# Paired latent heads: weighted sums as three fp32r products, and the X additions moved ahead of the maxima

## The diff under test

The weighted sum `pt` times `v` becomes `mm3` on high and low parts. So `v` and `pt` become fp32r with two parts; ScalarE's copies write the high parts, and VectorE makes the low parts: one 128x512 subtraction in every step for `pt`, and two in each pair for `v`. What waited for ScalarE's copy of `pt` or `v` now waits for VectorE's low part. In VectorE's order a step begins with the low part of `pt`, then comes an addition into `X` where there is one, and then the maximum, which stood in front before.

```diff
-        v = sb("pair_v", [P, NP, 2 * DV])
+        v = sb("pair_v", [P, 2, NP, 2 * DV], F32R)
-        pt = sb("pair_pt", [P, NP, NT])
+        pt = sb("pair_pt", [P, 2, NP, NT], F32R)
...
 # ScalarE
-                        last = act.copy(target(kind, u), bank(f))
+                        last = act.copy(target(kind, u)[:, 0], bank(f))
...
-                            act.copy(pt[:, :, q * P:(q + 1) * P], tb[q % 2][:].rearrange("p (k q) -> p k q", k=NP)).then_inc(s["pt_in"], 1)
+                            act.copy(pt[:, 0, :, q * P:(q + 1) * P], tb[q % 2][:].rearrange("p (k q) -> p k q", k=NP)).then_inc(s["pt_hi"], 1)
...
 # VectorE
-                    if kind in ("qr", "v"):
+                    if kind == "qr":
                         return
                     dve.wait_ge(s["f_hi"], split_place[f] + 1)
                     out, hi = target(kind, u)[:, 1], target(kind, u)[:, 0]
-                    dve.scalar_tensor_tensor(out=out, in0=bank(f), scalar=bias_of(r, kind, u), in1=hi.bitcast(F32),
-                                             op0=ALU.add, op1=ALU.subtract).then_inc(s["f_lo"], 1)
+                    if kind == "v":
+                        last = lo_part(dve, out, bank(f), hi)
+                    else:
+                        last = dve.scalar_tensor_tensor(out=out, in0=bank(f), scalar=bias_of(r, kind, u), in1=hi.bitcast(F32),
+                                                        op0=ALU.add, op1=ALU.subtract)
+                    last.then_inc(s["f_lo"], 1)
...
-                            if more:
-                                maximum(n + NP, q)
+                            dve.wait_ge(s["pt_hi"], n + 1)
+                            lo_part(dve, pt[:, 1, :, q * P:(q + 1) * P], tb[q % 2][:].rearrange("p (k q) -> p k q", k=NP),
+                                    pt[:, 0, :, q * P:(q + 1) * P]).then_inc(s["pt_lo"], 1)
                             at = NP * u + q
                             if r and at in add_at:
                                 tok = add_at[at]
                                 add(r - 1, tok, ob[out_bank[tok]])
+                            if more:
+                                maximum(n + NP, q)
...
 # TensorE, in weighted(r, u, half)
-                    pe.wait_ge(s["pt_in"], NP * h0 + 2 * half + 2)
+                    pe.wait_ge(s["pt_lo"], NP * h0 + 2 * half + 2)
                     if half == 0:
-                        pe.wait_ge(s["f_hi"], split_place["v", 1, r] + 1)
+                        pe.wait_ge(s["f_lo"], split_place["v", 1, r] + 1)
...
-                        done = pe.matmul(ob[0][:, cols], v[:, k, u * DV:(u + 1) * DV], pt[:, k, cols], start=k == 0, stop=k == NP - 1)
+                        done = mm3(pe, ob[0][:, cols], [v[:, h, k, u * DV:(u + 1) * DV] for h in range(2)],
+                                   [pt[:, h, k, cols] for h in range(2)], k == 0, k == NP - 1)
...
 # TensorE, ahead of the transposes of step n
-                                pe.wait_ge(s["pt_in"], n - 1)
+                                pe.wait_ge(s["pt_lo"], n - 1)
```

More of the change, by code:

```diff
@@ L1498, in latent_heads @@
         split_place = {f: n for n, f in enumerate(SPLIT)}
-        low_place = {f: n for n, f in enumerate(f for f in SPLIT if f[0] != "v")}
         slot = lambda r, u: 2 if u else r % 2
@@ L1507, in target @@
             if kind == "v":
-                return v[:, 2 * u:2 * u + 2, :]
+                return v[:, :, 2 * u:2 * u + 2, :]
             return (qn if kind == "qn" else kn)[:, u]
@@ L1825, in fill @@
                             pe.wait_ge(s["qr_in"], before[2] + 1)
-                        elif before[0] == "v":
-                            pe.wait_ge(s["f_hi"], split_place[before] + 1)
                         else:
-                            pe.wait_ge(s["f_lo"], low_place[before] + 1)
+                            pe.wait_ge(s["f_lo"], split_place[before] + 1)
                     piece = "q" if kind[0] == "q" else "kv"
@@ L1848, in scores @@
                     if q == 0:
-                        pe.wait_ge(s["f_lo"], low_place["qn", u, r] + 1)
+                        pe.wait_ge(s["f_lo"], split_place["qn", u, r] + 1)
                         pe.wait_ge(s["qr_dup"], DUP * (r + 1))
@@ L1932, in stage_latent1 @@
         g.s = sems("pair", "c_load a_exp consts q_load q_hi q_lo kv_load kv_hi kv_lo o_load o_hi o_lo rows0 rows1 dbu da scan z y f_ps f_hi f_lo "
-                           "qr_in qr_swap rot1 rot2 rot qr_hi qr_lo qr_dup s_ps nmax exp prec norm_dve norm_act t_ps2 pt_in o_ps ot_hi ot_lo w_ps x_add stats var eps rstd")
+                           "qr_in qr_swap rot1 rot2 rot qr_hi qr_lo qr_dup s_ps nmax exp prec norm_dve norm_act t_ps2 pt_hi pt_lo o_ps ot_hi ot_lo w_ps x_add stats var eps rstd")
         g.raw = {piece: sb(f"pair_raw_{piece}", [P, size]) for piece, (_, size) in W1_PIECES.items()}
```

## What the kernel has to compute

```python
# 16 heads; here they go in 8 pairs; T = 512, DN = DV = 128
scores = jnp.einsum('bhqd,bhkd->bhqk', q_full, k_full) / float(np.sqrt(DN + DR))
attn = jax.nn.softmax(scores, axis=-1)
out = jnp.einsum('bhqk,bhkd->bhqd', attn, v)
out = out.transpose(0, 2, 1, 3).reshape(B, T, H * DV)
return (out @ Wo.T, new_kr_cache)
```

## Baseline

| what | value |
|---|---|
| time, median of 3 runs (lowest to highest) | 780.2 us (779.2 to 783.0) |
| the profiled execution's own time | 779.83 us |
| its span on the slowest core | 778.0 us |
| spans of the eight cores | 768.9 to 778.0 us |
| busy over the whole span: TensorE / VectorE | 599.7 us (77%) / 573.1 us (74%) |
| busy over the whole span: ScalarE / GpSimd | 411.9 us (53%) / 431.7 us (55%) |
| 470 to 680 us: TensorE / VectorE busy | 187.57 / 169.74 of 210 us |
| 470 to 680 us: granted TensorE clock | 0.92 of full speed |

### Profiler output for the unedited kernel

The page is one execution under the profiler, slowest core; times in us unless marked ns, Lnnn a source line. Parts: engine busy times, 40 slices in busy tenths (PEclk is TensorE's granted clock), DMA queues, the critical chain, the costliest instruction groups (busy, mean ns, idle before and its releaser), DMA issues. The chain is left out here.

```text
span 778.0 us, 8600 instructions; the slowest of 8 cores (768.9 to 778.0 us)
## 1 busy us (share of the span) xinstructions
PE 599.7 (77%) x2738; PEld 480.0 (62%) x2738; DVE 573.1 (74%) x851; ACT 411.9 (53%) x732; POOL 431.7 (55%) x382
## 2 busy tenths in 40 slices
PE   4367698557939989875658796989898989898455
PEld 3246587435627868665636685868686868787322
DVE  4993966632999999983825787878787877876665
ACT  4566555355543354414525675667566676666322
POOL 0330655311693667402506998797879696858700
PEclk9757999777978999997878998999898989999959
DMA  8404225345772545324065444544333320301060
GB/s 223 128 28 107 69 75 131 75 128 156 196 269 70 174 129 166 88 80 115 1 84 92 77 80 72 83 71 84 69 83 64 70 74 24 86 23 19 0 223 27
DMA packets 33739, 74.16 MB, mean 95 GB/s; under 512 B 5744, under 2 KB 10992, under 8 KB 33184
## 3 DMA queue, kind: packets, MB, share of 16 engines
q1 hardware_dynamic: 33696, 73.63, 38.4%
HBM read 62.41 MB, written 4.92 MB: 87 GB/s over the span
## 5 line engine op out<-in xcount | busy, mean ns | idle before, releaser
L1760 DVE TENSOR_TENSOR_SCAN scan_state<-scan_da,scan_state 128x512 f32<-128x512 f32 x64 | 97.8, 1529 | 6.3 <-ACT scan_da L1638 4.1
L1576 POOL TENSOR_TENSOR scan_state<-scan_u,scan_rows_b 128x512 f32<-128x512 f32 x64 | 98.5, 1540 | 0.0
L1883 PE MATMUL pair_o<-pair_pt,pair_v 128*128 128x256 f32 x256 | 70.9, 426 | 24.1 <-DVE X L1755 24.1
L1596 POOL TENSOR_TENSOR scan_state<-scan_state,scan_rows_c 128x256 f32<-128x256 f32 x64 | 53.6, 838 | 64.2 <-DVE scan_state L1760 64.2
L1742 DVE TENSOR_REDUCE pair_nmax<-pair_s 128x1 f32<-128x512 f32 x64 | 43.8, 684 | 49.5 <-PE pair_s L1858 49.2
L1883 PEld LDWEIGHTS pair_o<-pair_pt,pair_v 128*128 128x128 f32 x256 | 54.0, 214 | 36.2 <-issue 26.9
L112 POOL TENSOR_TENSOR ffn_wgu<-down_raw,ffn_wgu 128x1024 fp32r<-128x1024 f32 x14 | 38.2, 2726 | 53.4 <-ACT ffn_wgu L960 53.4
L1598 POOL TENSOR_TENSOR scan_y<-scan_y,scan_state 128x256 f32<-128x256 f32 x64 | 53.1, 829 | 5.0
L1667 ACT COPY pair_pt<-pair_t 128x512 f32<-128x512 f32 x64 | 37.6, 588 | 30.0 <-PE pair_t L1900 30.0
L1642 ACT ACTIVATE pair_probs<-pair_s,pair_nmax 128x512 f32<-128x512 f32 x64 | 44.1, 689 | 10.9 <-DVE pair_nmax L1742 10.9
L1638 ACT ACTIVATE scan_da<-scan_dt,scan_a_all 128x512 f32<-128x512 f32 x64 | 46.5, 728 | 1.1 <-DVE scan_state L1760 1.1
(11 more groups left out here) (365 smaller groups left out, 2016.5 us busy)
## 6 DMA issues: line engine op xcount, KB each, us to landing
down_raw<-in_ffn_w SPq DMA_DIRECT2D x24, 352.0 KB, 3.5
ternary_raw<-in_ffn_w SPq DMA_DIRECT2D x24, 352.0 KB, 5.2
down_raw<-in_ffn_w SPq DMA_DIRECT2D x16, 512.0 KB, 6.1
pair_raw_q<-in_pair_w SPq DMA_DIRECT2D x8, 576.0 KB, 4.7
wq_dram<-ternary_quant SPq DMA_DIRECT2D x24, 176.0 KB, 2.5
wq<-wq_dram SPq DMA_DIRECT2D x3, 1408.0 KB, 11.7
ffn_draw<-in_ffn_w SPq DMA_DIRECT2D x16, 256.0 KB, 4.9
pair_raw_o<-in_pair_w SPq DMA_DIRECT2D x8, 512.0 KB, 4.1
```

The source lines that it names most:

```text
L1576: pool.tensor_tensor(st[:, m % 3], g.u[:, ct], rows_b[:, n % NROW], ALU.mult).then_inc(s["dbu"], 1)
L1596: pool.tensor_tensor(own, own, rows_c[:, n % NROW], ALU.mult).then_inc(s["z"], 1)
L1760: dve.tensor_tensor_scan(st[:, n % 3], da[:, n % 2], st[:, n % 3], 0.0, ALU.mult, ALU.add).then_inc(s["scan"], 1)
L1883: done = pe.matmul(ob[0][:, cols], v[:, k, u * DV:(u + 1) * DV], pt[:, k, cols], start=k == 0, stop=k == NP - 1)
```

## Forecast, written ahead of the run

The prediction had VectorE and TensorE take turns setting the pace. The addition ending 1.4 us later, less 0.9 us from TensorE, gave 0.5 us or somewhat more a pair, 4 to 8 us over eight: 785 us, range 774 to 797.

## Measured

Slower: a run takes 1.1% more time than it did.

The changed kernel takes 789.9 us (median of 4 runs, 787.6 to 794.6) against 781.5 us for the kernel before in the runs beside it. The ratio is 1.0114, with a 95% interval of 1.0065 to 1.0163: slower by about 1.1%, or 8.4 us. Ratios here compare fast executions alone, and can differ by up to 0.3% from the quotient of the medians. The profiled execution took 787.6 us, with a span of 785.8 us on its slowest core (776.5 to 785.8 us).

What follows compares the result with a forecast made beforehand.

Steps and rivals of the forecast that it cites:

- VectorE gains 6 us a pair, of which about 2.5 us lie on its chain.: Ten new 128x512 subtractions a pair cost VectorE 6 us; those at steps 2, 3, 6, 7, where it never idles, about 2.5.
- So the addition ends about 1.4 us later.: On VectorE, the addition into X at step 3 of a pair was to end about 1.4 us later than before.
- The addition ahead of the maximum gives 0.6 us back at step 3.: On VectorE, putting the addition into X before the maximum was to return 0.6 us at step 3 of a pair.
- TensorE's faster weighted sum returns 0.9 us.: On TensorE, the slow weighted sum behind the wait for X at step 3 was to get about 0.9 us faster.
- A pair grows by 0.5 us or somewhat more, over eight pairs.: Each pair of heads was to lengthen by 0.5 us or somewhat more, 4 to 8 us over eight pairs.
- VectorE's waits take up all subtractions: Rival: subtractions vanish in waits and TensorE's savings come through in seven pairs, 12 us less; faster by over 0.5%: 0.2.

## Afterwards

### Why the prediction was right, and where its steps were off

The forecast was 785 us (774 to 797), slower by 4 to 8 us, with VectorE's new subtractions as the cause. The kernel takes 789.9 us against 781.5 us, ratio 1.0114 (1.0065 to 1.0163), and the cause is the one named: the low parts on VectorE. With every other part of the change in place and no low parts made, the kernel took 773.9 us, ratio 0.992; the low parts take it from there to 1.0114, that is 1.94% or 15 us. Moving the addition into X ahead of the maximum (the order), by itself, made the kernel before 0.75% faster; so the change holds a gain and a larger loss, and its 1.1% is what is left. That the total came out so near the forecast is in part luck: several of its terms were off, some upward and some downward.

**"VectorE gains 6 us a pair, of which about 2.5 us lie on its chain."** The size was right: the new subtractions take 0.68 us each, 0.60 us apart. That waits would take up most of it was right as well, but what stayed visible was over-stated for the middle pairs. Over five middle pair lengths (medians of the eight cores) the kernel took 201.4 us before, 195.1 us with the order and the products alone, and 202.7 us with the low parts too: they cost 1.5 us a pair there, and the rest of the change hides nearly all of it. Single cores of one execution differ by up to 3 us over these five pairs, so a change of 1.3 us there, from 201.4 to 202.7 us, is hardly more than none. The timelines of one middle pair in the kernels before and after show where the 6 us went. VectorE's waits fell from 8.6 us (4.00, 0.63, 1.53, 0.33, 0.56 and 1.53) to 4.1 us (1.94, 0.82, 0.35 and 0.98), and its eight scan steps from 12.4 us (1.21, 1.22, 1.21, 1.73, 1.28, 1.76, 2.10 and 1.92) to 11.1 us (1.21, 1.22, 1.21, 1.21, 1.21, 2.26, 1.50 and 1.32): 4.5 and 1.3 us, together 5.8 of 6 us. So the length of that pair stayed: from one maximum of step 4 to the next it was 40.90 us before (562.05 to 602.95) and 40.91 us after (565.89 to 606.80).

**"So the addition ends about 1.4 us later."** This sum does not come out: 2.5 us on the chain less 0.6 us for the order is 1.9 us. In the middle pair just told the delay was smaller still. A pair has eight steps, 0 to 7, of 128 queries each; these are the maxima of step 4 between which the pair is measured, before and after. The addition of step 3, which comes between them, started at 595.67 us before and at 600.06 us after.

```profile
562.05 0.69 DVE L1742 TENSOR_REDUCE pair_nmax<-pair_s 128x1 f32<-128x512 f32 x1 [3.94 <-PE pair_s L1858]
...
602.95 0.69 DVE L1742 TENSOR_REDUCE pair_nmax<-pair_s 128x1 f32<-128x512 f32 x1 [4.00 <-PE pair_s L1858]
```

```profile
565.89 0.69 DVE L1745 TENSOR_REDUCE pair_nmax<-pair_s 128x1 f32<-128x512 f32 x1 [0.82 <-PE pair_s L1862]
...
606.80 0.69 DVE L1745 TENSOR_REDUCE pair_nmax<-pair_s 128x1 f32<-128x512 f32 x1 [0.82 <-PE pair_s L1862]
```

From the first maximum to the addition it is 33.62 us before and 34.17 us after, 0.55 us later; from the addition to the next maximum of step 4 7.28 and 6.74 us, 0.54 us back. The weighted sum in that stretch was 0.85 us faster, but the scores behind it took 0.31 us longer to the next maximum (2.92 and 3.23 us), for in the changed kernel the last of them still ran at a granted clock of 0.50. So the mechanism held, a later addition paid for by a faster weighted sum, but the pair did not grow.

**"The addition ahead of the maximum gives 0.6 us back at step 3."** It gives a little more: moved by itself it took the kernel from 781.1 to 775.3 us, 5.8 us for the seven pairs that have additions, 0.8 us a pair. From 470 to 690 us it shortened VectorE's waits for scores (38.5 to 28.3 us) as well as TensorE's wait for the addition (22.6 to 19.1 us).

**"TensorE's faster weighted sum returns 0.9 us."** The size held, but not by its working: 0.15 to 0.3 us a half, scaled by 3.75 to 1.89, is 0.3 to 0.6 us, and 0.9 us comes out only where the length of the old record, 3.75 us, is set against a distance between starts. Measured from its start to the next group, a half went from 3.54 to 2.69 us behind the wait, where the granted clock was 0.50 in both kernels, and elsewhere from 1.54 us to 1.44 us, and the old half made the first fp32r product behind it slower too (0.30 us to the next start instead of 0.12 us). What it returns did not hold: with the order and the products but no low parts the ratio is 0.992, with the order alone 0.9925. In the profiles the eight pairs together are 2.4 us shorter with the products, a third of a microsecond a pair. TensorE's saved time mostly becomes a longer wait for VectorE's addition (24.5 us in six waits against 19.1 us).

**"A pair grows by 0.5 us or somewhat more, over eight pairs."** The total was near, the spread was wrong. A middle pair grew by 0.25 us, the stretch from the first maximum to the first head of pair 1 by 1.7 us, and the stretch from the first head of pair 6 to the last head of pair 7 by 4.0 us. This is VectorE at the first steps of the last pair in the kernel before, from one low part of a finished weighted sum (`pair_ot`) to the next:

```profile
702.14 0.72 DVE L1737 SCALAR_TENSOR_TENSOR pair_ot<-pair_o,pair_bias,pair_ot 128x512 fp32r<-128x512 f32 x1
702.97 0.69 DVE L1742 TENSOR_REDUCE pair_nmax<-pair_s 128x1 f32<-128x512 f32 x1
703.58 1.36 DVE L1760 TENSOR_TENSOR_SCAN scan_state<-scan_da,scan_state 128x512 f32<-128x512 f32 x1
...
706.21 0.69 DVE L1742 TENSOR_REDUCE pair_nmax<-pair_s 128x1 f32<-128x512 f32 x1 [1.22 <-PE pair_s L1858]
...
707.41 1.65 DVE L1760 TENSOR_TENSOR_SCAN scan_state<-scan_da,scan_state 128x512 f32<-128x512 f32 x1
...
709.21 0.69 DVE L1742 TENSOR_REDUCE pair_nmax<-pair_s 128x1 f32<-128x512 f32 x1
...
716.32 0.75 DVE L1737 SCALAR_TENSOR_TENSOR pair_ot<-pair_o,pair_bias,pair_ot 128x512 fp32r<-128x512 f32 x1 [2.40 <-ACT pair_ot L1633]
```

And in the changed kernel:

```profile
706.68 0.72 DVE L1740 SCALAR_TENSOR_TENSOR pair_ot<-pair_o,pair_bias,pair_ot 128x512 fp32r<-128x512 f32 x1
707.33 1.27 DVE L112 TENSOR_TENSOR pair_v<-pair_g,pair_v 128x512 fp32r<-128x512 f32 x2
708.52 0.67 DVE L112 TENSOR_TENSOR pair_pt<-pair_t,pair_pt 128x512 fp32r<-128x512 f32 x1
709.12 0.67 DVE L1745 TENSOR_REDUCE pair_nmax<-pair_s 128x1 f32<-128x512 f32 x1
709.72 2.26 DVE L1763 TENSOR_TENSOR_SCAN scan_state<-scan_da,scan_state 128x512 f32<-128x512 f32 x1
...
713.74 2.18 DVE L1763 TENSOR_TENSOR_SCAN scan_state<-scan_da,scan_state 128x512 f32<-128x512 f32 x1
...
716.49 0.67 DVE L1758 TENSOR_TENSOR X<-X,pair_o 128x512 f32<-128x512 f32 x1
717.08 0.68 DVE L1745 TENSOR_REDUCE pair_nmax<-pair_s 128x1 f32<-128x512 f32 x1
...
724.05 0.75 DVE L1740 SCALAR_TENSOR_TENSOR pair_ot<-pair_o,pair_bias,pair_ot 128x512 fp32r<-128x512 f32 x1 [1.65 <-ACT pair_ot L1632]
```

From head to head it is 14.18 us before and 17.37 us after. The last pair has no projections for a next pair, so TensorE is early and VectorE had only 2.9 us of waits to give between 702.8 and 713 us; after the change it works without a wait from there to the last of these maxima, which starts 10.40 us behind `pair_ot` instead of 7.07 us. The low parts in between are about 3 us of that. The two scans shown add 1.4 us, for they fall beside instructions of GpSimd and take 2.26 and 2.18 us instead of 1.36 and 1.65 us; the addition that now comes first adds 0.6 us, and the waits that went take 1.2 us and some smaller gaps off. TensorE now waits 1.42 us for `pair_ot`, 0.96 us for an exponential and 2.37 us for X, against 1.47 us for X alone. The prediction had read one middle pair and multiplied it by eight.

**"VectorE's waits take up all subtractions", so that TensorE's savings come through: 768 us.** This rival of the forecast did not come about. Even with no subtraction made at all the kernel is at 773.9 us, so 768 us was out of reach.

One cause was not in the prediction: the low part stands at the head of its step, behind a wait for ScalarE's copy (24.1 us over the span) and ahead of the addition and the maximum. With it moved behind the maximum, the same work costs 5.3 us less: 784.5 us, ratio 1.0046 (1.0026 to 1.0065, which just touches the changed kernel's interval). So about a third of the low parts' 15 us is their place, with a wide margin. How the rest divides between VectorE's time and what later maxima do to the other engines was not taken apart, and no run made the subtractions without letting anything wait for them. In the changed kernel's trace TensorE did not wait for a low part from 470 to 690 us; its waits were 27.5 us for the addition into X and 0.2 us for an exponential. Whether the order is worth 0.75% with the low parts there also stays open: with the maximum put back in front of the addition the ratio was 1.0131 (1.0086 to 1.0175), an interval that overlaps the changed kernel's.

### What to carry to other kernels

Work that is put on an engine which alternates with another should stand where that engine waits, and behind whatever others wait for; here the same subtractions behind the maximum instead of ahead of it took 784.5 us instead of 789.9 us. Ask of each new instruction what it waits on and what queues up behind it. A change of several parts can hide a gain in a loss, so run each part alone; here the order by itself was worth 0.75%, and the extra work cost 1.94%. And look at the first and the last pass of a loop by themselves, where other work is missing and so are the waits that would have hidden the new work.

### What the runs showed of the hardware

Added work on VectorE made other instructions on it faster, taken over the whole kernel. The scan of VectorE and the multiplication on GpSimd that prepares the next one get in each other's way when they fall together. First the kernel before (GpSimd's timeline, then VectorE's):

```profile
574.96 1.29 POOL L1576 TENSOR_TENSOR scan_state<-scan_u,scan_rows_b 128x512 f32<-128x512 f32 x1
```

```profile
575.59 1.73 DVE L1760 TENSOR_TENSOR_SCAN scan_state<-scan_da,scan_state 128x512 f32<-128x512 f32 x1
```

Then the changed kernel:

```profile
574.48 1.29 POOL L1575 TENSOR_TENSOR scan_state<-scan_u,scan_rows_b 128x512 f32<-128x512 f32 x1
```

```profile
576.29 1.21 DVE L1763 TENSOR_TENSOR_SCAN scan_state<-scan_da,scan_state 128x512 f32<-128x512 f32 x1
```

Where GpSimd was still at work until 576.25 us, the scan ended 1.07 us behind it, and took 1.73 us. Where GpSimd had ended at 575.77 us, the scan took 1.21 us. In the medians of the eight cores all 64 scans take 98.4 us before and 92.7 us after. It is the low parts that push the scan out of GpSimd's way, and not the moved addition: with the addition moved and no low parts the scans took 101.6 us (105.5 us with the new products too), and with low parts and the addition back behind the maximum 92.0 us. It does not hold everywhere: in the last pair of the changed kernel two scans fell beside GpSimd and took 2.26 and 2.18 us. The low parts of the probabilities stay at 0.67 to 0.70 us throughout. The Trainium skill, in "SBUF — State Buffer", section "Who interferes with whom", says that a VectorE instruction with two SBUF inputs contends with a GpSimd instruction that reads SBUF, and that one with at most one SBUF input, outside the modes that use both of its port pairs, does not. The trace agrees on both: the scan reads two tiles from SBUF and stretches from 1.21 to 1.73 us, and the low part, which reads one operand from PSUM, has the same 0.67 to 0.70 us in all 64 places, 60 of which lie for over 0.3 us beside an instruction of GpSimd.
